# Causal mask of an attention stage: a VectorE multiplication and a GpSimd sign masking replaced by a GpSimd addition

**Profiler page.** How to read it: one execution, slowest core, us unless ns; L and a number is a source line. 1 busy time by engine, 2 the same in 40 slices (tenths; PEclk the granted TensorE clock), 3 DMA queues, 4 the chain that set the end, 5 groups by cost and what they waited for, 6 DMA issues and landing times. The chain is left out here.

```text
span 2993.0 us, 71194 instructions
## 1 busy us (share of the span) xinstructions
PE 2598.9 (87%) x23968; PEld 1790.7 (60%) x23968; DVE 2209.8 (74%) x4318; ACT 1853.9 (62%) x3747; POOL 1902.7 (64%) x1944
## 2 busy tenths in 40 slices
PE   7688988988989889889889898877997999999993
PEld 2356666656666566566566665653444676777772
DVE  6388988988988888889889898884775444455452
ACT  1187886887887877878778778780002444454451
POOL 5376876777777777777777777651112566666661
PEclk9889999999999999999999999888998999999996
DMA  5142122122121221221221212225414888888887
GB/s 164 32 113 80 46 76 72 45 74 66 52 72 49 71 69 44 72 76 44 72 67 52 73 48 71 73 82 189 159 55 146 195 203 198 198 190 197 176 190 225
DMA packets 188154, 312.44 MB, mean 104 GB/s; under 512 B 18560, under 2 KB 119808, under 8 KB 181312
## 3 DMA queue, kind: packets, MB, share of 16 engines
q1 hardware_dynamic: 149344, 214.31, 22.1%
q0 software_dynamic: 37632, 91.25, 15.5%
q10 hardware_dynamic: 864, 3.03, 0.3%
HBM read 357.28 MB, written 122.70 MB: 160 GB/s over the span
## 5 line engine op out<-in xcount | busy, mean ns | idle before, releaser
L907 POOL TENSOR_TENSOR a<-a,sign 128x512 f32<-128x512 f32 (+3 forms) x640 | 663.2, 1062 | 266.1 <-ACT a L792 250.4
L711 DVE SCALAR_TENSOR_TENSOR wt_lo<-p_turn,wt_hi 128x512 f16<-128x512 f32 (+3 forms) x640 | 372.9, 605 | 168.7 <-ACT wt_hi L803 165.7
L786 ACT ACTIVATE a<-p_score 128x512 f32<-128x512 f32 (+3 forms) x640 | 361.1, 564 | 121.4 <-PE p_score L538 121.2
L553 PE MATMUL p_turn<-ident_a,a 128*128 128x128 f32 x2176 | 359.0, 285 | 80.8 <-DVE wt_lo L711 64.3
L579 PE MATMUL p_z<-wt_hi,v_hi 128*128 128x128 f16 x2176 | 411.8, 228 | 14.2 <-DVE wt_lo L711 13.9
L579 PE MATMUL p_z<-wt_lo,v_hi 128*128 128x128 f16 x2176 | 411.6, 228 | 0.0
L579 PE MATMUL p_z<-wt_hi,v_lo 128*128 128x128 f16 x2176 | 410.6, 228 | 0.0
L803 ACT ACTIVATE wt_hi<-p_turn 128x512 f16<-128x512 f32 (+3 forms) x640 | 356.1, 575 | 74.4 <-PE p_turn L553 74.4
L553 PEld LDWEIGHTS p_turn<-ident_a,a 128*128 128x128 f32 x2176 | 267.6, 145 | 216.0 <-issue 108.0
L1448 POOL DMA_INDIRECT scratch_sum<-y,tok_at x160 | 253.9, 1587 | 195.8 <-ACT y L1517 121.0
L1478 PE MATMUL p_up<-xd_hi,wd 128*128 128x128 f16 x3840 | 345.1, 221 | 35.5 <-DVE xd_lo L1553 14.2
(11 more groups left out here) (184 smaller groups left out, 6839.9 us busy)
## 6 DMA issues: line engine op xcount, KB each, us to landing
wd<-scratch_wsplit SPq DMA_DIRECT2D x160, 1280.0 KB
we_in<-in_wexp SPq DMA_DIRECT2D x256, 160.0 KB, 2.5
scratch_wsplit<-we SPq DMA_DIRECT2D x256, 160.0 KB, 2.2
scratch_z<-z_half SPq DMA_DIRECT2D x64, 256.0 KB, 2.0
zs<-scratch_z SPq DMA_DIRECT2D x16, 1024.0 KB, 10.9
w_in<-in_wqkv SPq DMA_DIRECT2D x16, 768.0 KB, 4.1
sum<-scratch_sum SPq DMA_DIRECT2D x8, 1024.0 KB, 8.3
scratch_sum<-in_zero SPq DMA_DIRECT2D x18, 256.0 KB, 4.7
```

The source lines that it names most:

```text
L553: last = pe.transpose(p_turn[s][:, j * P:(j + 1) * P], a[i % 4][:, (b + j) * P:(b + j + 1) * P], ident[:, :])
L711: v.scalar_tensor_tensor(wt_lo[p % 2][:, b:b + m, :], p_turn[(bank_no(p) + n) % 2][:, 0:m * P].rearrange("p (j n) -> p j n", j=m), PS, wt_ ...
L786: act.activation(a[i % 4][:, c0:c0 + w], p_score[s][:, 0:w], ACT.Abs, scale=SCORE).then_inc(abs_done, 1)
L907: pool.tensor_tensor(a[i % 4][:, cols], a[i % 4][:, cols], sign[i % 4][:, cols], ALU.mult).then_inc(signed_done, 1)
```

**Starting point.**

| what | value |
|---|---|
| median of three runs | 2998.44 us (2983.03 to 3003.57) |
| profiled execution | 2994.87 us, span 2993.0 us |
| busy, PE | 2598.9 us (87%) |
| busy, DVE | 2209.8 us (74%) |
| busy, POOL | 1902.7 us (64%) |
| busy, ACT | 1853.9 us (62%) |
| attention stage (first to last masking) | 146.7 to about 2005 us |

**Task.**

```python
scores = jnp.einsum('bqhd,bkhd->bhqk', q, k) / ATTN_SCALE
causal = jnp.tril(jnp.ones((S, S), dtype=bool))
scores = jnp.where(causal[None, None], scores, jnp.zeros((), dtype=scores.dtype))
max_v = jnp.max(jnp.abs(scores), axis=-1, keepdims=True)
sgn = jnp.sign(scores)
attn_w = sgn * jnp.exp(sgn * scores - max_v)
attn = attn_w / (jnp.sum(jnp.abs(attn_w), axis=-1, keepdims=True) + 1e-06)
z = jnp.einsum('bkhd,bhqk->bqhd', v, attn)
```

**Modification.** GpSimd gets a new function, `mask_out`, that adds the mask to the last block of `a` in the tile's own step, behind the sign product of the tile before; VectorE's maximum waits for it. The mask is now 0 on and below the diagonal and -1e30 above, so that the exponential of a masked entry is zero and its sign no longer matters. VectorE's multiplication and GpSimd's masking of the signs, with the bfloat16 mask, are gone.

```diff
@@ VectorE, maximum(h, p)
                 v.wait_ge(abs_done, NCH * h + chunk_no(p + 1))
-                tri = a[i % 4][:, P * i:P * (i + 1)]
-                v.tensor_tensor(tri, tri, mask[:, :], ALU.mult).then_inc(masked, 1)
                 v.wait_ge(masked, NT * h + p + 1)
@@ GpSimd
-            pool.tensor_copy(mask16[:, :], mask[:, :]).then_inc(mask_done, 1)
-            pool.wait_ge(mask_done, 1)
...
+            def mask_out(h, p):
+
+                i = TILES[p]
+                pool.wait_ge(abs_done, NCH * h + chunk_no(p + 1))
+                tri = a[i % 4][:, P * i:P * (i + 1)]
+                pool.tensor_tensor(tri, tri, mask[:, :], ALU.add).then_inc(masked, 1)
+
             def put_sign(h, p):
                 i = TILES[p]
                 pool.wait_ge(sign_done, NCH * h + chunk_no(p + 1))
-                tri = sign[i % 4][:, P * i:P * (i + 1)]
-                pool.tensor_tensor(tri, tri, mask16[:, :], ALU.mult).then_inc(sign_masked, 1)
                 pool.wait_ge(exp_done, NT * h + p + 1)
-                pool.wait_ge(sign_masked, NT * h + p + 1)
@@ GpSimd, step(h, parity, i, prev)
                 if got := lagged(h, i, 1, prev):
                     put_sign(got[0], got[2])
+                if i < NT:
+                    mask_out(h, i)
                 if filler:
                     proj_low(filler[0], (parity + filler[1]) % 2, filler[2])
@@ host
-        "mask": np.tril(np.ones((P, P), np.float32)),
+        "mask": np.triu(np.full((P, P), -1e30, np.float32), 1),
```

More of the change, by code:

```diff
@@ L308, in attention_phase @@
         sem = lambda name: ctx.enter_context(nc.semaphore(name))
-        mask16 = sb("mask16", [P, P], BF16)
         ones = sb("ones", [P, P])
@@ L339, in attention_phase @@
         consts_set = sem("b_consts_set")
-        mask_done = sem("mask_done")
         w_loaded = sem("w_loaded")
@@ L352, in attention_phase @@
         masked = sem("masked")
-        sign_masked = sem("sign_masked")
         part_done = sem("part_done")
```

**Outcome.** Slower: a run takes 2.9% more time than it did.

The change makes the kernel slower: 3080.32 us (median, 3074.03 to 3085.0) against 2991.74 us of the kernel before in the same comparison, a ratio of 1.0292 (95% interval 1.0245 to 1.0339). The forecast was 3035 us in a range of 2960 to 3085 us: the right direction, but 37 us above the 2998.44 us that it started from, where 2.9% (some 88 us) was measured. One execution of the last kernel under Experiments took 8785.23 us, in a slower state, and is left out of that kernel's median.

The account below looks back on a forecast made before the run. The prediction took TensorE, kept waiting by VectorE in the attention stage, as the bound. From 2998.44 us, a net loss of 2.3 us times 16 heads, 37 us, gave 3035 us, range 2960 to 3085 us.

Parts of the forecast that it names:

- TensorE waits for VectorE: Attention stage: TensorE's idle time comes mostly from VectorE, 41.0 of 52.8 us before the transposes, 38.3 of 39.5 before the projections.
- What the freed time is worth: VectorE's masking, 125 us in all; steps where VectorE is waited for save 0.3 to 0.5 us each, some 3 per head.
- the other side: Attention stage: stalls fall where TensorE has queued work, 125 us freed cuts its waits, giving 2940 us; chance 0.2 faster by over 1%.
- The price of GpSimd's addition: GpSimd's new 128x128 addition per query tile costs about 0.43 us, the price of its old sign masking.
- The chain in the step that was read: One step: projection read, rotation, 4.13 us sign product, addition ending near 1024.3; VectorE's maximum starts some 1.7 us later.
- How many steps wait: VectorE's maximum behind GpSimd's addition: about five of 16 steps per head lose 1 to 1.8 us, some 7 us in all.
- How gain and loss were set against each other: Per head in attention: net loss of 4 us, a little over half exposed, 2.3 us times 16 heads, 37 us.
- The rival reading: Set for the experiments: waits only replace idle time, the cost lies in moved or changed work; no chance given.

Follow-up runs that it names:

- the last kernel under Experiments: The kernel after with GpSimd's addition ahead of the sign product in the steps of tiles 8 to 15, behind it in tiles 0 to 7: 3031.49 us, ratio 1.0118.

**Why the forecast had the direction, but one of two paths and less than half the size.**

The kernel is 2.9% slower because VectorE's row maximum now stands behind GpSimd's sign product of the tile before. The place alone makes the difference: with the same addition on the same engine, but ahead of the sign product, the kernel took 2973.76 us instead of 3080.32, 0.8% less than before the change. VectorE waited 236.6 us for the addition in the one order and 33.8 us in the other, and TensorE was idle for 483.1 us in the one and 416.7 us in the other.

**TensorE waits for VectorE: held.** The forecast said that what counts is when VectorE gets through its step. TensorE's idle time ahead of the projections, nearly all ended by VectorE's read of the projection before, rose from 77.1 to 157.7 us, while the profiled execution grew by 84 us. VectorE's read stands right behind the maximum in its order, and the projections have one PSUM buffer, so a late maximum can pass to TensorE there.

**What the freed time is worth: the size held, in part by luck.** The forecast counted 3 us per head, 48 us, for VectorE's freed time, as time that others no longer wait for VectorE. With only these 256 multiplications left out of the kernel before, it took 2943.98 us instead of 2998.20, 54 us less, near the 2940 us that the forecast named for the other side. But TensorE's idle time fell by 12.3 us only; 40.8 us are shorter busy time of TensorE with the same instructions, at a granted clock of 0.946 instead of 0.935 of full (a mean over stretches at 2.4 and at 1.2 GHz). The four executions of that kernel had 0.943 to 0.948, the seven of the kernel before beside them 0.933 to 0.938, so the difference belongs to the kernels; no run shows how VectorE's shorter step brings it about.

**The price of GpSimd's addition: held.** It was put at 0.43 us; the median was 0.455 us, the mean 0.490 us.

**The chain in the step that was read: held.** In tile 14 the maximum was to start about 1.7 us late, behind rotation, product and addition. VectorE stood idle there for 1.61 us on that addition.

**How many steps wait: this step failed.** The forecast took five of 16 steps with 1 to 1.8 us each, 7 us per head, and gave one path for them: the addition stands behind the sign product, and that behind a rotation that waits for VectorE's projection read. After the change 11 of 16 steps wait, up to 2.3 us, 14.7 us per head. In five of them a rotation that waits stands ahead of the product, and these make 6.7 us, as counted. The other path was put at nothing: the sign product itself waits for ScalarE's exponentials (250.4 us in all before the change, 327.1 us after it), and the addition behind it waits along. Six steps stand behind such a wait, and they make the missing 8.0 us per head.

**How gain and loss were set against each other: this failed too, and in the other direction.** The forecast subtracted first, 7 less 3 us, and took a little over half of the remaining 4 us as exposed, since VectorE has idle time among the short tiles. But the gain arrives whole and the loss in part. Against the kernel without VectorE's masking, which has the same VectorE work and none of these waits, the kernel after is 136 us slower, as much as 58% of the 236.6 us that VectorE waits. So 136 less 54 us, some 82 us, 5.1 us per head where the forecast had 2.3. The share was right for the waits and wrong for the gain: with the forecast's own 7 and 3 us, 58% of the one less all of the other is some 1 us per head, 17 us in all. That the forecast came as near as 37 us is luck: this error made up for a part of the missing waits. Nor do the short tiles take the waits up: with the addition ahead of the product in the steps of tiles 0 to 7 alone the kernel took 3026.6 us, in those of tiles 8 to 15 alone 3031.49 us, so that either half mends about half of the loss.

**The rival reading, that the cost lies in the work and not in the order: fell, with a remainder.** With the same work and only the addition's place changed, the kernel is 0.8% faster than before instead of 2.9% slower. One wait added to the kernel before, with no work moved, made it 7.0% slower, though a part of that is VectorE's masking, which took 102.8 us longer. With the -1e30 addition on VectorE and no masking on GpSimd it was still 0.8% slower than before, although it had less to do: VectorE's masking took 688 ns on average instead of 494 ns. That this is the remainder is read from the rows, not tested. The Trainium skill, page "Perfetto Trace Analysis", section "Optimizing Scalar/DVE Operations", warns that moving work from VectorE to GpSimd might not help because the two share an SBUF read port. For this change that was not what cost: VectorE's busy time fell by 126 us, as much as its masking had taken (126.6 us), and its loss is waiting.

What stays open: the kernel with the addition ahead of the product is 30 us slower than the one without VectorE's masking. In the profiled executions TensorE's idle time ahead of the transposes differs by about as much (112.5 against 80.6 us), most of it ended by VectorE's low halves (94.0 against 70.0 us). GpSimd's 299.8 us of idle time until the last absolute values are there may be what makes them late; no run isolated it. Open, too, is why the granted clock differs from kernel to kernel, and how much of each difference in time it brings.

**What to carry to other kernels.**

When a small operation is moved to an engine with idle time, look at what stands ahead of it in that engine's order, and at whom its consumer will wait for: here 0.45 us of work put its consumer behind up to 4.5 us of another tile's work, and moving the same instruction a few lines up turned 2.9% slower into 0.8% faster. Price the freed time and the new waits apart, each with its own exposed share, and count the waits in every step of the period, by every path on which the instruction ahead can be late: here the product's own wait for the exponentials made 8.0 of 14.7 us per head.

**What the runs showed of the hardware.**

VectorE's 128x128 float32 multiplication of two SBUF operands takes 0.27 us at its shortest, but where it started while GpSimd was in a `tensor_tensor` it ended just behind that instruction. With a wait for the sign product added to the kernel before, so that it was released together with GpSimd's next instruction, its median was 1.157 us: started at 1043.74 beside a GpSimd subtraction that ended at 1044.75, it ended at 1044.90. In that trace all 205 maskings that began under a GpSimd instruction ended 0.15 to 0.17 us behind it, and the other 51 took 0.27 to 0.29 us. The Trainium skill, page "SBUF — State Buffer", section "Who interferes with whom", states that a VectorE instruction with two SBUF inputs contends with a GpSimd instruction that reads SBUF, and calls the contention for the shared port pair an exclusive lock; these durations agree. It made the added wait dearer: 103 us of longer masking beside 170.6 us of waiting for the product.

TensorE's granted clock fell right after a wait. In the kernel before TensorE had stood idle for 2.29 us until VectorE's projection read was done; from 1018.2 to 1021.4 the granted clock was 0.52 of full, nearly all of it at 1.2 GHz, and from 1021.6 to 1025.0 it was 0.98, nearly all at 2.4 GHz. A matmul of one shape took 0.63 us in the first stretch and 0.38 us in the second:

```profile
1018.22 0.56 PE L515 MATMUL p_proj<-x_hi,w_hi 128*128 128x512 f16 x1 [2.29 <-DVE by_sin L651]
...
1019.00 0.63 PE L515 MATMUL p_proj<-x_lo,w_hi 128*128 128x512 f16 x1
...
1022.13 0.38 PE L515 MATMUL p_proj<-x_lo,w_hi 128*128 128x512 f16 x1
```

Not every wait was followed by it: in the kernel after, the projection matmul that started at 1070.74 after 2.06 us of idle time took 0.23 us at a granted clock of 1.00, and the next of its shape, without a wait, 0.22 us.
